# A gated RWKV-6 layer: the output gate's projection as three fp16 products, with new order lists on all engines

## The chip, the core and the metric

The kernel runs on one core of a Trainium2 chip. The metric is the device time of one execution in microseconds (us), as the median of three runs. TensorE does matrix products, VectorE, ScalarE and GpSimd do elementwise work, and SyncE issues transfers; in the profile they are PE, DVE, ACT, POOL and SP.

## The reference

For each of 16 sequences of 512 tokens with 256 channels, the layer does this (cut to what matters):

```python
xn = layernorm(x)
delta = shifted(xn) - xn
xp = tanh((xn + delta * mu0) @ W_x0.T)               # rank 5 x 32
mus = einsum('blnr,hnr->blnh', xp, W_x2) + x_bias    # five mixes: r, w, k, v, g
r, w, k, v = projections of xn + delta * mus[i]
g = (xn + delta * mu_g) @ W_g.T                      # the product that the change touches
o = rwkv6_scan(r, k, v, -exp(w), bonus)              # recurrence over the tokens
o = groupnorm(o) * silu(g)
s = o @ W_o.T
h = gelu(xn @ binarize(w1).T + b1)                   # the feed-forward, 256 -> 1024 -> 256
out = x + s * silu(h @ binarize(w2).T + b2)
```

## The kernel before

Channels lie on the 128 partitions, tokens along the free axis; one sequence is one "row" of the program, 16 in all. Three rows are in flight. In the loop body they are called A (just loaded, in its layer norm and feed-forward), F (in its projections) and K (in its scan and output). A step is a small function such as `ffn1(row, m)`; it waits on semaphores, does its instructions and increments a semaphore. Each of the five engines has an order written out by hand: a list `first`, a list `body` that a hardware loop runs 13 times, and a list `last`. An engine works through its own list strictly in turn, so a step that waits holds up all behind it on that engine.

The steps that the prediction speaks of, by engine:

- TensorE: `x_transpose` (L1356), `ffn1` (64 matmuls of 128x512 a row in fp16 with `ffn2`: the activations are split in a high and a low half), `mix_rank` (fp16, three products), `mus` (five a row), `w_rank`, `w_proj`, `r_proj`, `k_proj`, `v_proj`, `g_proj` (fp32, four 512-column matmuls a row, which the profile records as eight), `diagonal`, `level` 0 to 5 (64x64 matmuls of the scan), `k_transpose`, `updates`, `attend_states`, `attend` 0 and 1, `o_transpose` 0 and 1 (L1560), `o_proj`, `s_transpose` (L1573).
- VectorE: `mix` (L952, reads the output of `mus` and frees its PSUM), `r_step` (L1028), `select` (L1015, one after each level), `ln_stats_step` (L887 to L896), `states`, `spread` (L1050), `o_variance`, `o_normalise`, `shift` (L909), `diagonal_out` (L1000), `residual` (L1086).
- ScalarE: `x_out` (L415), `x_high` (L420), `gelu` (L430), `expand` (L447), `k_out` (L493), `v_out` (L498), `o_square` (L515), `z_out` (L532).
- GpSimd: `h_low` (L729), `mix_sum` (L740, writes the projection's input y into one of the two halves of `yy`), `diagonal_in` (L756), `k_step` (L722), `x_low` (L763), `o_power` 0 and 1 (L770).

`x_low` is what `ffn1(A, 0)` waits for; it runs behind `o_power(K, 1)` in GpSimd's list:

```python
def x_low(n, p, _):
    pool.wait_ge(xnT_ready, n)
    pool.wait_ge(xh_ready, n)
    pool.tensor_tensor(xl[:, :, :], xnT[:, :, 1:T + 1], xh[:, :, :], ALU.subtract)\
        .then_inc(xl_ready, 1)
```

`front_ps` (two PSUM banks) is shared by `mix_rank`, all `mus` and all projections, so each of them waits until the one before has been read. `v_out` frees it for `g_proj`, `k_out` for `mus(F, 4)`, and `mix(F, 3)` for `k_proj`.

## Time and profile before

| | us |
|---|---|
| median of 3 runs | 851.38 (849.2 to 852.19) |
| the profiled execution | 850.88 |
| its span, first to last instruction | 849.1 |
| PE busy | 772.2 (91%) |
| DVE busy | 670.1 (79%) |
| ACT busy | 663.4 (78%) |
| POOL busy | 528.8 (62%) |
| mean granted TensorE clock | 0.982 of full speed |

The span is the profiled execution on the core; 1.8 us of the execution's time lie around it. Busy time of PE is the union of its matmuls. A record of a 512-column fp16 matmul is 0.38 us long, but the next one starts about 0.216 us later: the records overlap, and the prediction counts from start to start.

### The profile page before, as it was taken

Reading aid. Unit: us, or ns where it says so; the run is one execution under the profiler, and the core shown is the slowest. Engines: PE = TensorE matmul, PEld = TensorE weight load, DVE = VectorE, ACT = ScalarE, POOL = GpSimd, SP = SyncE. Lnnn points to the kernel's source line nnn. Section 1 sums busy time; section 2 is a strip of 40 time slices with the busy share of each in tenths; the row PEclk is TensorE's granted clock in tenths of the full one; section 3 lists DMA queues with packets and bytes.
Section 4 is the critical chain, followed back from the end, with each engine's and each line's share of the span. In section 5 each row is a group of like instructions: output and inputs, shape, how many; then the busy total and the mean of one; then the engine's idle time right before and its main releaser. Section 6 shows DMA issues by size and latency. Waiting matters only on the chain. (4 is left out here: it accounts for less than half of the span.)

```text
span 849.1 us, 23630 instructions
## 1 busy us (share of the span) xinstructions
PE 772.2 (91%) x8608; PEld 441.1 (52%) x8608; DVE 670.1 (79%) x1173; ACT 663.4 (78%) x1094; POOL 528.8 (62%) x393
## 2 busy tenths in 40 slices
PE   1879999999999999999999999999999999998755
PEld 0334645556464555656465565646455465645443
DVE  4967778878888788888888887898878888887553
ACT  5768787897978789797878879787887979786432
POOL 2657658486675848577575857756584766757321
PEclk9999999999999999999999999999999999999958
DMA  9201012030200203030020303012020302101100
GB/s 328 85 2 51 2 37 66 1 101 0 74 25 18 81 3 96 0 98 1 23 76 7 92 0 99 0 40 59 11 88 0 99 0 63 36 16 59 38 15 25
DMA packets 41115, 40.60 MB, mean 48 GB/s; under 512 B 6400, under 2 KB 39936, under 8 KB 40576
## 3 DMA queue, kind: packets, MB, share of 16 engines
q1 hardware_dynamic: 40512, 36.05, 14.1%
...
## 5 line engine op out<-in xcount | busy, mean ns | idle before, releaser
L729 POOL TENSOR_TENSOR hl<-hf,hh 128x512 f16<-128x512 f32 x128 | 153.8, 1206 | 93.2 <-ACT hf L430 91.7
L447 ACT ACTIVATE Rx<-RK 32x256 f32<-32x256 f32 x384 | 160.5, 418 | 14.3 <-PE back_ps L1346 4.9
L740 POOL TENSOR_TENSOR yy<-yt,xnT 128x1024 f32<-128x1024 f32 x80 | 160.4, 2006 | 2.6 <-DVE yt L952 2.5
L952 DVE SCALAR_TENSOR_TENSOR yt<-front_ps,xb_s,delta 128x512 f32<-128x512 f32 x160 | 112.8, 747 | 33.0 <-PE front_ps L1346 30.5
L430 ACT ACTIVATE hh<-hid_ps,b_s,alpha 128x512 f16<-128x512 f32 x128 | 99.3, 775 | 31.4 <-PE hid_ps L1346 24.3
L770 POOL TENSOR_TENSOR rs<-ss,minus_half 128x8 f32<-128x8 f32 x32 | 68.6, 2157 | 81.9 <-DVE ss L1059 81.9
L1015 DVE COPY_PREDICATED PT<-masks_s,back_ps 128x512 f32<-128x512 uint8 x96 | 87.2, 908 | 34.4 <-PE back_ps L1346 32.3
L1346 PE MATMUL hid_ps<-xh,sign 128*128 128x512 f16 x256 | 98.1, 383 | 12.4 <-POOL xl L763 7.8
L1346 PE MATMUL ffn_ps<-hh,sign 128*128 128x512 f16 x256 | 97.9, 382 | 1.3 <-POOL hl L729 1.3
L430 ACT ACTIVATE hf<-hid_ps,b_s,alpha 128x512 f32<-128x512 f32 x128 | 98.7, 771 | 0.0
L1346 PE MATMUL hid_ps<-xl,sign 128*128 128x512 f16 x256 | 98.0, 383 | 0.0
L1346 PE MATMUL ffn_ps<-hl,sign 128*128 128x512 f16 x256 | 97.5, 381 | 0.0
L1346 PEld LDWEIGHTS back_ps<-Rx,RK 64*64 64x64 f32 x3072 | 55.6, 137 | 58.0 <-issue 58.0
L1346 PE MATMUL back_ps<-Rx,RK 64*64 64x64 f32 x3072 | 68.3, 227 | 15.2 <-DVE PT L1015 13.3
L722 POOL TENSOR_TENSOR RK<-RK,D 128x256 f32<-128x256 f32 x80 | 53.9, 674 | 36.8 <-PE back_ps L1346 36.7
L756 POOL TENSOR_TENSOR PT<-ident_q,p 128x1024 f32<-128x1024 f32 x16 | 30.6, 1912 | 62.0 <-DVE p L1000 62.0
L1346 PE MATMUL back_ps<-og,wo_s 128*128 128x512 f32 x128 | 60.7, 619 | 3.3 <-DVE og L1073 3.3
L1028 DVE TENSOR_TENSOR RK<-RK,D 128x256 f32<-128x256 f32 x80 | 54.7, 684 | 7.7 <-ACT Rx L447 7.7
L1346 PE MATMUL front_ps<-wv_s,yy 128*128 128x256 f32 x256 | 58.0, 380 | 2.2 <-issue 1.5
L1346 PE MATMUL front_ps<-yy,wg_s 128*128 128x512 f32 x128 | 57.8, 594 | 1.4 <-ACT vf L498 1.4
L408 ACT ACTIVATE xt<-xt,offset,rstd 128x256 f32<-128x256 f32 x64 | 33.2, 590 | 27.7 <-DVE offset L902 27.7
L1346 PE MATMUL front_ps<-xps,wx_s 128*128 128x512 f16 x160 | 47.5, 378 | 7.3 <-issue 3.0
...
## 6 DMA issues: line engine op xcount, KB each, us to landing
...
xps<-xph SPq DMA_DIRECT2D x128, 32.0 KB, 1.9
xps<-xpl SPq DMA_DIRECT2D x128, 32.0 KB, 1.9
...
```

The lines of the kernel that those rows point to most:

```text
L408: last = act.activation(xt[:, c, :], xt[:, c, :], ACT.Identity, bias=offset[:, c:c + 1], scale=rstd[:, c:c + 1])
L430: act.activation(dst[:, m % 2, :], hid_ps[:, m % 2, :], ACT.Gelu, bias=b1_s[:, m:m + 1], scale=alpha1[:, m:m + 1]).then_inc(done, 1)
L447: last = act.activation(dst, src, ACT.Copy)
L722: pool.tensor_tensor(early, early, decay_of(l, 1), ALU.mult).then_inc(k_upd, 1)
L729: pool.tensor_tensor(hl[:, m % 2, :], hf[:, m % 2, :], hh[:, m % 2, :], ALU.subtract)\
L740: pool.tensor_tensor(yy[:, o % 2, :].rearrange("p (a t) -> p a t", a=HB), yt[:, o % 2, :].rearrange("p (a t) -> p a t", a=HB), xnT[:, :, 1 ...
L756: pool.tensor_tensor(PT[:, :, :], ident_q[:, :].unsqueeze(1).to_broadcast([P, CH, Q]), p0[:, :].unsqueeze(2).to_broadcast([P, CH, Q]), ALU ...
L770: pool.tensor_tensor(rs[:, half], ss[:, half], minus_half[:, half], ALU.pow)\
L952: last = dve.scalar_tensor_tensor(yt[:, o % 2, a * T:(a + 1) * T], front_ps[:, a * T:(a + 1) * T], xb_s[:, a, k:k + 1], delta[:, a, :], AL ...
L1015: dve.copy_predicated(dst, msk, src).then_inc(sel_done, 1)
L1028: dve.tensor_tensor(late, late, decay_of(l, 0), ALU.mult).then_inc(r_upd, 1)
L1346: last = pe.matmul(dst, a, b, start=start and k == 0, stop=stop and k == len(pairs) - 1, skip_group_check=True)
```

## The change

Four things. `g_proj` takes y and the weights in two fp16 halves each and does three products (high by high, low by high, high by low) in twelve matmuls in place of four in fp32. y's high half is written by a new step of ScalarE, `yg_high`, the low half by a new step of GpSimd, `yg_low`; the weights are split once by VectorE in `scale_gn`. `g_proj` waits for `ygl_ready` where it waited for `y_ready`. And the order lists of all five engines are new, with the loop body cut at another place: rows' steps that stood at the end of one turn of the body now stand at the start of the next.

```diff
+        wg_h = sb("wg_h", [P, HB, VD], F16)
+        wg_l = sb("wg_l", [P, HB, VD], F16)
+        ygh = sb("ygh", [P, HB, T], F16)
+        ygl = sb("ygl", [P, HB, T], F16)
...
+            def yg_high(n, p, _):
+                act.wait_ge(y_ready, NMU * p + 5)
+                wait(act, g_psum, p)
+                act.activation(ygh[:, :, :].rearrange("p a t -> p (a t)"), yy[:, 0, :], ACT.Copy)\
+                    .then_inc(ygh_ready, 1)
...
-                used = (w1_psum, r_psum, k_psum, v_psum, g_psum)
+                used = (w1_psum, r_psum, k_psum, v_psum, ygl_ready)
...
+            def yg_low(n, p, _):
+                pool.wait_ge(ygh_ready, n)
+                wait(pool, g_psum, p)
+                pool.tensor_tensor(ygl[:, :, :].rearrange("p a t -> p (a t)"), yy[:, 0, :],
+                                   ygh[:, :, :].rearrange("p a t -> p (a t)"), ALU.subtract).then_inc(ygl_ready, 1)
...
             def scale_gn(n, p, _):
                 dve.wait_ge(const_loaded, 16 * len(loads))
+                dve.tensor_copy(wg_h[:, :, :], wg_s[:, :, :]).then_inc(wg_high, 1)
+                dve.wait_ge(wg_high, 1)
+                dve.tensor_tensor(wg_l[:, :, :], wg_s[:, :, :], wg_h[:, :, :], ALU.subtract)
...
             def g_proj(n, p, _):
                 pe.wait_ge(v_ready, n)
-                pe.wait_ge(y_ready, NMU * p + 5)
+                pe.wait_ge(ygl_ready, n)
+                once(pe, gn_ready, n)
                 for a in range(HB):
-                    last = project(front_ps[:, a * T:(a + 1) * T], wg_s[:, :, a * P:(a + 1) * P], 4)
+                    cols = slice(a * P, (a + 1) * P)
+                    last = mm(front_ps[:, a * T:(a + 1) * T],
+                              [(w[:, k, cols], y[:, k, :]) for k in range(HB)
+                               for w, y in ((wg_h, ygh), (wg_l, ygh), (wg_h, ygl))])
```

Of the order lists, two places. First TensorE in the loop body, from the end of `attend(K, 1)` to `ffn1(A, 0)`. Before:

```order
L1356 MATMUL hid_ps<-ident_s,xt 128x128 x8
L1346 MATMUL ffn_ps<-hh,sign 128x512
L1346 MATMUL ffn_ps<-hl,sign 128x512
L1346 MATMUL ffn_ps<-hh,sign 128x512
L1346 MATMUL ffn_ps<-hl,sign 128x512
L1346 MATMUL front_ps<-yy,wg_s 128x512 x4
L1560 MATMUL back_ps<-ident_s,on 128x128 x4
```

Then follow `ffn2(F, 7)`, the other `o_transpose` and `ffn1(A, 0)`. In the changed kernel the stretch begins ahead of `attend(K, 1)` and reads:

```order
L1386 MATMUL hid_ps<-ident_s,xt 128x128 x8
L1376 MATMUL back_ps<-vf,PT 64x64 x16
```

Behind these two come eight `ffn_ps` matmuls (`ffn2(F, 6)` and `ffn2(F, 7)`), the twelve of `g_proj`, of which the last three are shown, and then:

```order
L1376 MATMUL front_ps<-ygh,wg_h 128x512
L1376 MATMUL front_ps<-ygh,wg_l 128x512
L1376 MATMUL front_ps<-ygl,wg_h 128x512
L1594 MATMUL back_ps<-ident_s,on 128x128 x8
L1376 MATMUL hid_ps<-xh,sign 128x512
L1376 MATMUL hid_ps<-xl,sign 128x512
```

What moved: `attend(K, 1)` changed places with `x_transpose(A)`, `ffn2(F, 7)` went from behind `o_transpose(K, 0)` to ahead of `g_proj`, and the two `o_transpose` now follow each other. The set of steps between the end of `attend(K, 0)` and `ffn1(A, 0)` is the same.

Second GpSimd in the loop body, from `x_low(A)` to `mix_sum(A, 0)`, which gives the input of `w_rank`. Before:

```order
L763 TENSOR_TENSOR xl<-xnT,xh 128x1024
L727 ISA
L729 TENSOR_TENSOR hl<-hf,hh 128x512
L727 REGISTER_ALU
L729 TENSOR_TENSOR hl<-hf,hh 128x512
L756 TENSOR_TENSOR PT<-ident_q,p 128x1024
L714 ISA
L722 TENSOR_TENSOR RK<-RK,dF 128x256
L736 ISA
L740 TENSOR_TENSOR yy<-yt,xnT 128x1024
```

In the changed kernel:

```order
L764 TENSOR_TENSOR ygl<-yy,ygh 128x1024
L793 TENSOR_TENSOR rs<-ss,minus_half 128x8 x2
L786 TENSOR_TENSOR xl<-xnT,xh 128x1024
L744 ISA
L746 TENSOR_TENSOR hl<-hf,hh 128x512
L744 REGISTER_ALU
L746 TENSOR_TENSOR hl<-hf,hh 128x512
L779 TENSOR_TENSOR PT<-ident_q,p 128x1024
L731 ISA
L739 TENSOR_TENSOR RK<-RK,dF 128x256
L744 REGISTER_ALU
L746 TENSOR_TENSOR hl<-hf,hh 128x512
```

Next is `mix_sum(A, 0)`. What moved: `h_low(A, 2)` now stands ahead of `mix_sum(A, 0)`, where it stood behind it and `k_step(F, 1)`; and `yg_low(F)` is new ahead of the `o_power` pair. On TensorE `ffn2(A, 2)` went ahead of `level(F, 1)` and `w_rank(A)`, and `ffn1(A, 4)` behind `w_rank(A)`. In the later part of the body `ffn1(F, 6)`, which stood between `k_transpose(K)` and `mus(F, 4)`, now stands ahead of `level(K, 5)`:

```order
L1376 MATMUL back_ps<-Rx,RK 64x2x32 x16
L1473 REGISTER_ALU
L1376 MATMUL front_ps<-yy,wk_s 128x512 x2
L1535 REGISTER_ALU
L1538 MATMUL back_ps<-ident_s,RK 128x128 x4
L1376 MATMUL front_ps<-xps,wx_s 128x512 x2
L1376 MATMUL back_ps<-vf,Kt 32x64 x28
```

So `mus(F, 4)` (fourth matmul row) follows `k_transpose` at once. On ScalarE `x_out(A)` stands between the two `o_square`, and `z_out(F)` ahead of `x_high(A)`, where it stood behind `g_tanh` and `o_affine`. On VectorE `ln_stats_step(A)` stands ahead of `select(K, 4)` and `mix(F, 3)`, where it stood behind `select(K, 5)`.

In the list `first`, VectorE does `alpha_out` before `split_xp` and `centre_wv` after `masks_in`, and TensorE does `ffn2(ROW0, 6)` and `ffn2(ROW0, 7)` ahead of `g_proj(ROW0)`. In `last`, `ffn2` steps of the last row stand elsewhere between the levels.

## Rows read from the trace of the kernel before

**Rows 1.** Busy time by engine of one turn of the loop and its two stretches

```profile
core 0: us, PE busy (x) PEld busy (x) DVE busy (x) ACT busy (x) POOL busy (x), PEclk, DMA share, GB/s
404.87:453.79 48.92, 47.31 (x539) 27.19 (x540) 40.77 (x73) 40.78 (x69) 33.06 (x24) 1.00 0.14 43
396.34:404.87 8.53, 8.17 (x72) 5.11 (x68) 5.67 (x10) 7.56 (x12) 6.53 (x3) 1.00 0.00 0
```

**Rows 2.** Timeline of PE: start, length, what, idle before with releaser

```profile
404.87 0.38 PE L1346 MATMUL hid_ps<-xh,sign 128*128 128x512 f16 x1 [0.36 <-issue]
...
406.59 3.60 PE L1346 MATMUL back_ps<-og,wo_s 128*128 128x512 f32 x8
...
421.22 1.08 PE L1346 MATMUL front_ps<-yy,ww_s 128*64 128x256 f32 x8
422.86 0.69 PE L1346 MATMUL back_ps<-Rx,RK 64*64 64x64 f32 x32 [0.55 <-DVE PT L1015]
...
433.16 1.98 PE L1346 MATMUL front_ps<-yy,wk_s 128*128 128x512 f32 x4
434.97 0.60 PE L1504 MATMUL back_ps<-ident_s,RK 128*128 128x128 f32 x4
...
436.27 0.59 PE L1346 MATMUL front_ps<-xps,wx_s 128*128 128x512 f16 x2
...
443.05 1.09 PE L1346 MATMUL back_ps<-Sx,RK 64*64 64x128 f32 x28
444.29 2.08 PE L1346 MATMUL back_ps<-vf,PT 64*64 64x64 f32 x64
446.31 1.09 PE L1356 MATMUL hid_ps<-ident_s,xt 128*128 128x128 f32 x8
...
448.10 3.60 PE L1346 MATMUL front_ps<-yy,wg_s 128*128 128x512 f32 x8
451.53 0.60 PE L1560 MATMUL back_ps<-ident_s,on 128*128 128x128 f32 x4
```

**Rows 3.** Timeline of POOL

```profile
402.70 2.06 POOL L763 TENSOR_TENSOR xl<-xnT,xh 128x1024 f16<-128x1024 f32 x1
...
416.24 1.90 POOL L756 TENSOR_TENSOR PT<-ident_q,p 128x1024 f32<-128x1024 f32 x1 [3.59 <-DVE p L1000]
...
419.09 1.99 POOL L740 TENSOR_TENSOR yy<-yt,xnT 128x1024 f32<-128x1024 f32 x1
...
435.76 1.14 POOL L729 TENSOR_TENSOR hl<-hf,hh 128x512 f16<-128x512 f32 x1
...
447.16 4.50 POOL L770 TENSOR_TENSOR rs<-ss,minus_half 128x8 f32<-128x8 f32 x2 [4.73 <-DVE ss L1059]
```

**Rows 4.** Timeline of ACT

```profile
405.23 1.44 ACT L532 ACTIVATE zh<-ffn_ps,b_s,alpha 128x512 f32<-128x512 f32 x2
...
435.17 0.60 ACT L493 ACTIVATE rkF<-front_ps 128x512 f32<-128x512 f32 x1 [0.71 <-PE front_ps L1346]
...
448.77 1.04 ACT L420 ACTIVATE xh<-hid_ps 128x1024 f16<-128x1024 f32 x1
```

**Rows 5.** Timeline of DVE

```profile
413.88 0.69 DVE L1086 TENSOR_TENSOR xres<-back_ps,xres 128x512 f32<-128x512 f32 x1
...
435.89 1.04 DVE L896 TENSOR_SCALAR var_eps<-meanvar 128x4 f32<-128x4 f32 x1
...
440.47 2.48 DVE L1050 COPY Sx<-St 32x448 f32<-32x448 f32 x4
```

**Rows 6.** PE near the start: a long wait in row 0, and row 1's first feed-forward step

```profile
47.76 3.57 PE L1346 MATMUL front_ps<-yy,wk_s 128*128 128x512 f32 x4 [3.12 <-DVE yt L952]
...
64.32 0.38 PE L1346 MATMUL hid_ps<-xh,sign 128*128 128x512 f16 x1
```

**Rows 7.** Busy time and granted clock behind that wait, and late in the kernel

```profile
47.70:51.20 3.50, 3.44 (x5) 1.36 (x6) 0.92 (x2) 0.00 (x0) 2.86 (x2) 0.53 0.00 0
784.00:804.00 20.00, 15.90 (x199) 9.53 (x197) 11.80 (x22) 8.86 (x16) 4.55 (x3) 1.00 0.07 27
```

More of the change, by code:

```diff
@@ L1176, in first @@
                 do(take, ROW0)
-                do(r_step, ROW0, 0)
-                do(decays, ROW0, range(1, 4))
-                do(bonus_in, ROW0)
+                do(scale_gn, ROW0)
                 do(shift, ROW1)
@@ L1183, in first @@
                 do(y0_low, ROW1)
+                do(decays, ROW0, range(1, 4))
+                do(bonus_in, ROW0)
+                do(decays, ROW0, range(4, 7))
+                do(r_step, ROW0, 0)
+                do(split_xpw, ROW1)
                 do(diagonal_out, ROW0)
-                do(decays, ROW0, range(4, 7))
-                do(split_xpw, ROW1)
                 do(split_xp, ROW1)
+                do(mix, ROW1, 0)
                 do(r_step, ROW0, 1)
-                do(mix, ROW1, 0)
                 do(select, ROW0, 0)
@@ L1251, in body @@
                 do(spread, K)
-                do(ln_offset, A)
-                do(decays, F, range(1, 4))
                 do(bonus_in, F)
-                do(z_silu, K)
                 do(o_variance, K, 0)
-                do(take, F)
                 do(o_variance, K, 1)
@@ L1714, in body @@
                 do(mus, A, 1)
-                do(ffn1, A, 4)
+                do(ffn2, A, 2)
                 do(level, F, 1)
-                do(w_rank, A)
-                do(level, F, 2)
-                do(mus, A, 2)
-                do(ffn2, A, 2)
-                do(ffn1, A, 5)
-                do(w_proj, A)
-                do(level, F, 3)
-                do(r_proj, A)
-                do(level, F, 4)
-            def last():
+            def last():
+                do(ffn1, ROWZ, 4)
+                do(w_rank, ROWZ)
+                do(ffn2, ROWZ, 3)
+                do(mus, ROWZ, 2)
+                do(ffn1, ROWZ, 5)
+                do(level, ROWY, 2)
+                do(ffn1, ROWZ, 6)
+                do(w_proj, ROWZ)
+                do(level, ROWY, 3)
+                do(r_proj, ROWZ)
+                do(level, ROWY, 4)
                 do(mus, ROWZ, 3)
-                do(ffn2, ROWZ, 3)
+                do(ffn2, ROWZ, 4)
                 do(level, ROWY, 5)
@@ L1734, in last @@
                 do(updates, ROWY)
+                do(ffn1, ROWZ, 7)
+                do(ffn2, ROWZ, 5)
                 do(v_proj, ROWZ)
-                do(ffn1, ROWZ, 6)
                 do(attend_states, ROWY)
@@ L1749, in last @@
                 do(level, ROWZ, 0)
-                do(ffn1, ROWZ, 7)
-                do(ffn2, ROWZ, 5)
+                do(ffn2, ROWZ, 6)
                 do(level, ROWZ, 1)
```

422 lines of the change are left out of this document (217 added, 205 removed).

## The prediction

> **What bounds the kernel now.** I read the busy shares over one turn of the loop first. A turn is 48.92 us, from one `ffn1(A, 0)` to the next; PE is busy for 47.31 of it, DVE and ACT for 40.8, POOL for 33.1, at full clock [rows 1]. So PE looks like the bound, with 1.61 us idle a turn. Then I read PE's timeline for where those waits lie, and the timelines of POOL, ACT and DVE around them for what would wait next if PE had less to do. The reader is to see that two stretches of the turn are already fixed by chains through other engines, and PE is merely nearly as long as they are.
>
> Call a the end of `attend(K, 0)` and b the start of `ffn1(A, 0)`. `attend` 0 and 1 take 444.29 to 446.31 together, so a is at 445.30 [rows 2]; b is at 404.87 + 48.92 = 453.79 [rows 1, 2]. So a to b is 8.49 us, and b to the next a 40.43.
>
> The first chain, from a to b: `o_square`, `o_variance`, then the pair `o_power` on POOL starts at 447.16, 1.86 after a, and takes 4.50; `x_low` takes 2.06 and begins right behind it (402.70 in the turn before), and `ffn1` starts 0.11 after its end, which is 404.76 [rows 2, 3]. 1.86 + 4.50 + 2.06 + 0.11 = 8.53, which is the whole stretch. PE sat idle for 0.36 us there [rows 2]: its work is 8.1.
>
> The second chain: `residual(K, 0)` at 413.88, then `diagonal_out`, `diagonal_in` at 416.24, `k_step`, `mix_sum(A, 0)` at 419.09 to 421.08, and `w_rank` at 421.22 [rows 2, 3, 5]. It too arrives just in time.
>
> **The change part by part.**
>
> *g's product.* Before, `g_proj` runs from 448.10 to 451.53: 3.43 us [rows 2]. After it is twelve fp16 matmuls. Eight of that size take 406.59 - 404.87 = 1.72, so 0.215 each [rows 2], and twelve 2.58. PE's work falls by 0.85 a row, 13.6 over 16 rows.
>
> *The splits.* `yg_high` should cost ACT 1.04 as `x_high` (same elements and output type) [rows 4], `yg_low` should cost POOL 2.0 as `x_low` or `mix_sum` [rows 3]. ACT has 8.1 and POOL 15.9 us idle a turn [rows 1]. POOL waited 4.73 us ahead of the `o_power` pair [rows 3], and that is where `yg_low` goes; I find it done some 2.5 us before `o_power` is wanted. I take nothing for it on the path. Without that cover it would cost 2.0 a row. Splitting the weights is about 1 us of DVE, once.
>
> *From a to b in the new order.* The steps on PE are the same ones, so its work is 8.1 - 0.85 = 7.3. The chain: `o_square(K, 0)` still follows a at once, so `o_power` starts at a + 1.9, the pair ends at a + 6.4. Meanwhile ACT has `x_out` (from a + 1.15), `o_square(K, 1)` (2.15), `v_out` (to 3.6), then `z_out`, which now waits for `ffn2(F, 7)`, over at a + 3.85: 3.85 + 1.44, then `x_high` 1.0, at a + 6.25 [rows 4]. So `x_low` cannot start before a + 6.3 by either way, and b stays at a + 8.5. The 0.85 us come back as a wait: I expect 1.1 to 1.4 us of idle in two pieces, before the second `o_transpose` (`o_normalise(K, 1)` needs the second `o_power`) and before `ffn1(A, 0)`. Worth of the product in this stretch: zero.
>
> *From b to `w_rank`.* Same steps on PE before and after by count (an `ffn2` for an `ffn1`). `s_transpose(K, 0)` ends at b + 8.6 both times, `residual(K, 0)` is over at b + 9.7 (413.88 + 0.69 - 404.87) [rows 2, 5]. After it come `split_xpw` 0.7, small decays 0.6 and `diagonal_out` 0.2, so `diagonal_in` at b + 11.2, against 416.24 - 404.87 = 11.37 before [rows 3]. From its start to that of `mix_sum(A, 0)` it was 2.85 [rows 3]; now `h_low(A, 2)` stands between, 1.14 more [rows 3]. So `mix_sum(A, 0)` starts at 11.2 + 2.85 + 1.14 = 15.2, ends at 17.2, and `w_rank` starts at b + 17.3. Before it was 421.22 - 404.87 = 16.35 [rows 2]. Loss: 0.95.
>
> *From `w_rank` to `mus(F, 4)`.* Before, 436.27 - 421.22 = 15.05, with waits of 0.55 and some smaller ones, 0.9 in all [rows 2]. The 0.55 was `level` 2 on `select` 1, and with `mus` and two feed-forward steps ahead of it now that wait goes. But `ffn1(F, 6)` no longer stands between `k_transpose` and `mus(F, 4)`. `k_proj` ends at 434.97, and `k_out`, which frees its PSUM, at 435.77, so `mus` can start 0.9 after `k_proj` [rows 2, 4]; `k_transpose` fills 0.44 of it, and 0.46 is a new wait. PE's own work is 14.15, so 14.6 + 0.1 = 14.7. `mus(F, 4)` at b + 32.0, against 31.4 before (436.27 - 404.87). Net loss 0.6 to 0.7.
>
> *To the next a.* From `mus(F, 4)` through `mix`, `states` and `spread` (over at 442.95) to `attend_states` at 443.05 is 6.78 [rows 2, 5]; nothing in this chain is shorter now. So the loss of 0.7 stays, and a turn is 49.6.
>
> *A neighbour of this.* `ln_stats_step` now comes ahead of `select(K, 4)` and `mix(F, 3)`, on which `level` 5 and `k_proj` wait. Its last instruction took 1.04 us at 435.89 and ended with POOL's `h_low` (435.76 + 1.14 = 436.90) [rows 3, 5]; behind a `mix_sum` of 1.99 it could take that long. Alone it would be some 0.2. By my count POOL is in `mix_sum(A, 2)` then, but frees it in time for `mix(F, 3)`. I take 0 for it; the bounds are 0 and 0.7 a row. The Trainium skill, "SBUF — State Buffer", section "SBUF: two separate sides", says that VectorE in a two-port mode and GpSimd hold one pair of ports as an exclusive lock for a whole instruction; this trace agrees, with the 1.04 that ends with `h_low`. By it I would expect the 0.7 whenever a long GpSimd step starts first.
>
> *Start and end.* In row 0 `k_proj` waited 3.12 us for `mix(ROW0, 3)` and then ran at half clock, 3.4 us [rows 6, 7]. The new `first` has the same VectorE load ahead of it, except that `alpha_out` comes early; I find `k_proj` about 1.2 us earlier, and `ffn1` of row 1, which was at 64.32 [rows 6], about 2.4 earlier, the rest being the shorter product. Bounds: 0 and 4. At the end the last rows' `g_proj` and a better filled `o_transpose` give 0.3 to 1; I take 0.5.
>
> *Sum*: 14 turns (row 1 to row 15, each from `ffn1` 0 to `ffn1` 0) by 0.7 is +9.8; -2.4, -0.5: +6.9. On the profiled 850.88, which is 0.5 below the median, that is 857.8; I say 858.
>
> **Rivals.**
>
> *PE's work decides after all (faster).* If the chain from a to b were shorter than the row says, or slid (an earlier a on the side of `attend_states`), the 0.85 would be kept. For it: PE is 97% busy and everything else 83% or less [rows 1]. Against: the chain's four pieces sum to the stretch within 0.04. It decides from the point where `x_low` starts before a + 5.5. With the full 0.85 a row the time is 850.9 - 13.6 = 837; with half a microsecond a row, 14 x 0.5 + 2.9 = 9.9 less, 841. Chance 0.24.
>
> *The waits add up further.* The port lock, 0.7 more a turn, or `select` and `r_step` held likewise: 1.3 a turn, 18.2 - 2.9 = +15: 866. Chance 0.16.
>
> *No difference.* If `h_low(A, 2)` costs the chain only part of its length, a turn loses 0.2, and the start pays for it: 851. Chance 0.10.
>
> *The clock.* TensorE fell to 0.53, the 1.2 GHz level, only behind the 3.12 us wait; between 784 and 804, with PE busy for 15.9 of 20, it stayed at 1.00 [rows 6, 7]. The new waits are at most 1.4. So I give 0.03 within the second rival; half clock for a few microseconds a turn would be above 880. The Trainium skill, "TensorE: Matmul & The Clock Gate", section "HAM oscillation — how this bites in real kernels", warns of such idling in each iteration.
>
> **How the numbers follow.** My forecast, +0.4 to +1.0 a turn, has 0.50 and its own range is 853 to 862. The range of 842 to 868 leaves out some 0.2: most of the faster case's lower part and the tail of the second rival. About 0.3% (2.6 us) is what a measurement of this kernel can tell. Below 848.8: 0.24. Within: 0.10. Above 853.9: 0.66.
>
> **What would show it.** In the profile after: the turn (say `o_transpose` to `o_transpose`) at 49.6; `g_proj` from start to next start 2.58; PE idle ahead of `ffn1(A, 0)`, released by `x_low`, near 0.8, and ahead of the second `o_transpose`, by `o_normalise`, near 0.5; `w_rank` waiting for `mix_sum`; a wait of 0.46 ahead of `mus(F, 4)`, on `k_out`; `yg_low` never the releaser of `g_proj`; PE busy about 8 to 14 us less in all. I am wrong if `x_low` starts earlier than a + 6.3, or `w_rank` at less than b + 16.5.

## The result, and the profile after

The changed kernel takes 886.58 us, median of 4 runs (882.92 to 890.32), against 851.27 for the kernel before: 1.0421 times the time, 95% interval 1.0383 to 1.0459. That is slower, as forecast in sign, and outside the range of 842 to 868. The profiled execution has a span of 886.2 us, against 849.1.

One turn and its stretch from the end of `attend(K, 0)` (a) to `ffn1(A, 0)` (b), the same view as [rows 1]:

```profile
408.68:417.40 8.72, 7.68 (x72) 4.65 (x69) 4.98 (x8) 7.13 (x10) 6.61 (x4) 1.00 0.00 0
417.40:468.81 51.41, 47.12 (x543) 26.72 (x544) 40.52 (x73) 41.51 (x70) 35.98 (x25) 1.00 0.14 41
```

A turn is 51.41 us in place of 48.92: +2.49, where +0.7 was forecast. The reader is to see that TensorE has no more work: it is busy for 47.12 us in place of 47.31, and idle for 4.29 in place of 1.61. GpSimd is 2.9 us busier, with `yg_low`, and still has 15.4 us idle. TensorE's timeline of that turn, as [rows 2] (start, length, operation, idle before it and its releaser):

```profile
412.52 0.38 PE L1376 MATMUL front_ps<-ygh,wg_h 128*128 128x512 f16 x1
...
415.11 1.37 PE L1594 MATMUL back_ps<-ident_s,on 128*128 128x128 f32 x8
...
434.23 0.60 PE L1376 MATMUL front_ps<-xps,wx_s 128*128 128x512 f16 x2 [2.30 <-DMA xps<-xpl]
...
436.41 0.87 PE L1376 MATMUL front_ps<-yy,ww_s 128*64 128x256 f32 x6
...
451.08 0.59 PE L1376 MATMUL front_ps<-xps,wx_s 128*128 128x512 f16 x2 [0.34 <-ACT rkF L500]
```

`g_proj` takes 415.11 - 412.52 = 2.59 us. The largest wait of the turn is new: 2.30 us ahead of `mus(A, 1)`, for the transfers of `xpl` that `stack` makes. The waits of TensorE from row 1 to row 15 (in all, how often, the longest):

```profile
PE front_ps L1376 <- DMA xps<-xpl: 30.1, 14, 2.3
PE hid_ps L1376 <- issue: 12.9, 14, 0.9
PE back_ps L1376 <- DVE xres L1113: 7.0, 15, 1.1
PE front_ps L1376 <- ACT rkF L500: 5.1, 15, 0.3
```

Why the transfers are late is read from VectorE, GpSimd and SyncE's queue in that stretch:

```profile
427.92 0.61 DVE L1021 TENSOR_TENSOR D<-D 128x32 f32<-128x32 f32 x3
428.93 0.17 DVE L1027 COPY p<-back_ps 128x16 f32<-128x16 f32 x1 [0.41 <-issue]
429.33 2.31 DVE L967 TENSOR_TENSOR xpl<-xpt,xph 128x512 f16<-128x512 f32 x1 [0.22 <-issue]
```

```profile
429.19 1.90 POOL L779 TENSOR_TENSOR PT<-ident_q,p 128x1024 f32<-128x1024 f32 x1 [1.86 <-DVE p L1027]
431.05 1.29 POOL L739 TENSOR_TENSOR RK<-RK,dF 128x256 f32<-128x256 f32 x1
...
433.42 2.17 POOL L757 TENSOR_TENSOR yy<-yt,xnT 128x1024 f32<-128x1024 f32 x1
```

```profile
427.19 0.40 SPq L367 DMA_DIRECT2D out_y<-xres  x1
428.21 0.38 SPq L345 DMA_DIRECT2D xt<-in_x  x1
428.77 1.19 SPq L361 DMA_DIRECT2D xps<-xph  x2
431.67 1.14 SPq L361 DMA_DIRECT2D xps<-xpl  x2
```

`diagonal_out` (`p`) now stands ahead of `split_xp` (`xpl`) on VectorE. It frees GpSimd's `diagonal_in`, which starts 0.14 us before `split_xp`; `split_xp` takes 2.31 us, ends behind `diagonal_in`, and the first transfers of `xpl` are issued at 431.67, right behind it. In the kernel before it stood ahead of `diagonal_out` and took 0.69:

```profile
414.87 0.69 DVE L940 TENSOR_TENSOR xpl<-xpt,xph 128x512 f16<-128x512 f32 x1 [0.30 <-ACT xpt L463]
```

TensorE's clock, in the turn whose `mus(A, 1)` is due at 485.6:

```profile
484.00:486.00 2.00, 0.36 (x2) 0.21 (x3) 2.00 (x3) 0.82 (x2) 2.00 (x2) 1.00 0.18 49
486.00:488.00 2.00, 2.00 (x38) 1.18 (x35) 2.00 (x4) 1.95 (x5) 1.00 (x1) 0.73 0.18 49
488.00:490.00 2.00, 2.00 (x20) 0.82 (x12) 1.34 (x2) 1.28 (x2) 1.58 (x2) 0.50 0.20 53
490.00:492.00 2.00, 2.00 (x11) 0.90 (x10) 0.31 (x1) 1.77 (x5) 2.00 (x2) 0.92 0.21 58
```

Behind that wait the granted clock falls to 0.50, the 1.2 GHz level, and by these rows stays there for some 3.4 us. It happened in 3 of the 14 turns, which are 52.71 or 52.72 long: 3.9 us in all. In the kernel before no turn between row 0 and the last rows has it.

From `ffn1` of row 1 (61.72, before 64.32) to that of row 15 (781.22, before 747.17) the kernel loses 36.6 us: 2.6 in the first two turns together, 2.5 in each of the other twelve, and these 3.9. Behind `ffn1` of row 15 it loses 3.1 more; ahead of row 1 it wins 2.6. That is the difference of the spans, 37.1.

### The profile page after: what moved, and what is told of

The parts are those of the page before. It is cut to its first block and busy times, and to the rows that moved or that the text cites. A ratio compares the mean times of both kernels' runs of the same rounds, so it can differ in the third digit from the quotient of the medians.

```text
span 886.2 us, 23939 instructions
## 1 busy us (share of the span) xinstructions
PE 771.5 (87%) x8672; PEld 434.8 (49%) x8672; DVE 674.4 (76%) x1175; ACT 674.3 (76%) x1110; POOL 570.9 (64%) x409
## 5 line engine op out<-in xcount | busy, mean ns | idle before, releaser
L757 POOL TENSOR_TENSOR yy<-yt,xnT 128x1024 f32<-128x1024 f32 x80 | 162.9, 2036 | 2.8 <-DVE yt L979 2.8
L793 POOL TENSOR_TENSOR rs<-ss,minus_half 128x8 f32<-128x8 f32 x32 | 64.2, 2010 | 45.1 <-DVE ss L1086 45.1
L1376 PE MATMUL front_ps<-xps,wx_s 128*128 128x512 f16 x160 | 48.1, 382 | 38.7 <-DMA xps<-xpl 30.1
L1376 PEld LDWEIGHTS back_ps<-Rx,RK 64*64 64x64 f32 x3072 | 56.2, 139 | 50.5 <-issue 50.5
L739 POOL TENSOR_TENSOR RK<-RK,D 128x256 f32<-128x256 f32 x80 | 56.7, 709 | 34.7 <-PE back_ps L1376 34.6
L1055 DVE TENSOR_TENSOR RK<-RK,D 128x256 f32<-128x256 f32 x80 | 44.7, 559 | 17.4 <-ACT Rx L454 17.4
L528 ACT ACTIVATE on<-back_ps 128x512 f32<-128x512 f32 x32 | 19.1, 597 | 48.0 <-PE back_ps L1376 48.0
L1084 DVE TENSOR_REDUCE ss<-on 128x8 f32<-128x512 f32 x32 | 22.0, 686 | 44.1 <-ACT on L528 44.0
```

The costliest lines, as they stand in the source:

```text
L739: pool.tensor_tensor(early, early, decay_of(l, 1), ALU.mult).then_inc(k_upd, 1)
L757: pool.tensor_tensor(yy[:, o % 2, :].rearrange("p (a t) -> p a t", a=HB), yt[:, o % 2, :].rearrange("p (a t) -> p a t", a=HB), xnT[:, :, 1 ...
L793: pool.tensor_tensor(rs[:, half], ss[:, half], minus_half[:, half], ALU.pow)\
L1055: dve.tensor_tensor(late, late, decay_of(l, 0), ALU.mult).then_inc(r_upd, 1)
L1084: dve.tensor_reduce(ss[:, half], on[:, half, :], AX_X, ALU.add).then_inc(ss_ready[b], 1)
L1376: last = pe.matmul(dst, a, b, start=start and k == 0, stop=stop and k == len(pairs) - 1, skip_group_check=True)
```

## The experiments

Turns are given from one `spread` to the next in the middle rows, without those that had the clock fall. All ratios are against the kernel before, run on the same chip; times of kernels run at different times are compared by them.

| kernel | us | ratio, 95% interval | turn, us |
|---|---|---|---|
| before | 851.27 | 1 | 48.90 |
| changed | 886.58 | 1.0421, 1.0383 to 1.0459 | 51.41 |
| e1_splitxp_first | 876.12 | 1.0294, 1.0277 to 1.0311 | 50.98 |
| e2_fp32_g_new_order | 894.17 | 1.0512, 1.0483 to 1.0542 | 51.75 |
| e3_product_old_order | 866.87 | 1.0195, 1.0175 to 1.0216 | 49.80 |
| e4_diag_first_in_before | 878.36 | 1.0325, 1.0308 to 1.0342 | 50.97 |
| e5_product_offset_early | 870.76 | 1.0239, 1.0220 to 1.0257 | 50.10 |
| e6_low_on_vector | 852.83 | 1.0041, 1.0022 to 1.0061 | 48.75 |
| e7_product_offset_low_vector | 869.86 | 1.0233, 1.0215 to 1.0251 | 49.67 |
| e8_new_order_three_swaps | 899.29 | 1.0584, 1.0565 to 1.0603 | 52.02 |
| e9_product_offset_gpsimd | 867.51 | 1.0197, 1.0180 to 1.0214 | 49.81 |
| e10_product_low_vector_head | 860.13 | 1.0120, 1.0102 to 1.0138 | 49.05 to 49.31 |
| e11_new_order_stack_early | 881.45 | 1.0358, 1.0340 to 1.0375 | 51.35 |
| e12_yg_low_on_vector | 863.02 | 1.0149, 1.0121 to 1.0177 | 49.18 |
| e13_new_order_load_ahead | 879.16 | 1.0344, 1.0316 to 1.0373 | 51.02 |
| e14_new_order_decays_ahead | 873.25 | 1.0272, 1.0244 to 1.0300 | 50.55 |
| e15_yg_low_halves | 854.67 | 1.0048, 1.0035 to 1.0062 | 49.07 |
| e16_new_order_ffn2_behind | 874.71 | 1.0285, 1.0270 to 1.0301 | 50.60 |
| e17_low_vector_fp32_head | 849.35 | 0.9991, 0.9983 to 1.0000 | 48.74 |

### The order of two steps on VectorE

The theory is the one read above: `split_xp` is held behind `diagonal_in`. The rival is that the product, or the rest of the new order, costs the time. e1 undoes the one swap in the changed kernel:

```diff
 body, VectorE of the changed kernel
-                do(diagonal_out, K)
                 do(split_xp, F)
+                do(diagonal_out, K)
```

> The changed kernel with one swap in VectorE's loop body: split_xp(F) ahead of diagonal_out(K), as before the change. Theory A (diagonal_out lets GpSimd start diagonal_in, which holds the ports that split_xp needs; split_xp takes 2.31 us in place of 0.69 and mus(A, 1) waits 2.30 us for the transfers behind it): split_xp 0.7 us, that wait under 0.6 us; but w_rank then waits for mix_sum(A, 0), so a turn falls only from 51.41 to about 50.8, the time to about 878. Theory B (the transfers are late because of SyncE's queue, not of split_xp): the wait stays near 2 us and the time near 886. Theory C (all of the 2.3 us is on the path): a turn of 49.4, 858 us.

e4 gives the kernel before the changed kernel's order of these steps (small decays, `diagonal_out`, `split_xp`), and changes nothing else:

```diff
 body, VectorE of the kernel before
-                do(split_xp, A)
                 do(decays, F, range(4, 7))
                 do(diagonal_out, F)
+                do(split_xp, A)
                 do(mix, A, 0)
```

> The kernel before with one swap in VectorE's loop body: decays 4 to 6 and diagonal_out(F) ahead of split_xp(A). Theory A (port clash with diagonal_in): split_xp grows from 0.69 to about 2.3 us, mus(A, 1) waits near 2 us, and a turn grows by 1.5 to 2.1 us: 870 to 879. Theory B (no clash): split_xp stays 0.7 us and comes 1.3 us later; a turn grows by at most 0.4: below 857.

VectorE in e1, then in e4, then the two largest waits of TensorE in e4:

```profile
427.16 0.69 DVE L967 TENSOR_TENSOR xpl<-xpt,xph 128x512 f16<-128x512 f32 x1 [0.64 <-issue]
427.77 0.17 DVE L1027 COPY p<-back_ps 128x16 f32<-128x16 f32 x1
```

```profile
427.43 0.17 DVE L1000 COPY p<-back_ps 128x16 f32<-128x16 f32 x1 [0.85 <-PE back_ps L1346]
427.73 2.40 DVE L940 TENSOR_TENSOR xpl<-xpt,xph 128x512 f16<-128x512 f32 x1
```

```profile
PE front_ps L1346 <- DMA xps<-xpl: 22.9, 12, 1.9
PE back_ps L1346 <- DVE PT L1015: 6.6, 12, 0.6
```

In e4 `split_xp` takes 2.40 in place of 0.69, and the kernel before gets 3.2% slower, 2.07 us a turn. The hold is shown in both kernels: ahead of `diagonal_out` the step takes 0.69, behind it 2.31 or 2.40. The 2.07 are not the hold alone: `split_xp` also starts 1.36 later (11.36 behind b in place of 10.00), as `diagonal_out` first waits 0.85 for TensorE, and no run separates the two.

Undoing the swap in the changed kernel wins 10 us, not 30, as theory A of e1 said: the wait of `mus(A, 1)` falls from 2.30 to 0.6 to 1.2, and no turn but one has the clock fall any more. In its place TensorE waits 0.61 for `p0` ahead of `level(F, 0)` and 0.29 for `mix_sum` ahead of `w_rank`, since `diagonal_out` now stands behind `split_xp` and `diagonal_in` starts at b + 12.61 in place of b + 11.79. Either order of the two steps makes one of two chains late. The turn only falls by 0.43.

### The product and the order apart

e2 is the changed kernel with the fp32 `g_proj` of the kernel before and no split:

```diff
-                pe.wait_ge(ygl_ready, n)
-                once(pe, gn_ready, n)
+                pe.wait_ge(y_ready, NMU * p + 5)
...
-                do(yg_high, F)
...
-                do(yg_low, F)
```

> The changed kernel's order lists with g's projection in fp32 as before, without yg_high, yg_low and the weight split. Theory A (the stretch from attend(K, 0) to ffn1(A, 0) is set by the chain through o_power and x_low, so the shorter product is worth nothing there): within 4 us of the changed kernel, 882 to 890. Theory B (the product's 0.85 us a row counts): 13 us slower, 899. Theory C (the two split steps themselves cost time on ScalarE and GpSimd): faster than 882.

e3 is the kernel before with the product and its splits alone:

```diff
 body of ScalarE, then of GpSimd
                 do(gelu, F, 7)
+                do(yg_high, F)
                 do(ln_apply, A)
...
                 do(h_low, F, 7)
+                do(yg_low, F)
                 do(o_power, K, 0)
```

> The kernel before, with its own order lists, and only the three-product g_proj with yg_high (behind gelu(F, 7)) and yg_low (behind h_low(F, 7)) put in. Theory A (chain through o_power and x_low sets the stretch): a turn stays at 48.9 +- 0.3, time 847 to 856. Theory B (PE's work decides): a turn of 48.1, time 838. Theory C (the split steps delay others): above 856.

So the slowdown is the new order's: it is there without the product (e2, 1.0512). e2's 894 us lie between theory A and theory B. In the new order the product with its splits is worth 51.75 - 51.41 = 0.34 us a turn, and one clock fall fewer (e2 has four). From a to b e2 has 8.71 us and the changed kernel 8.72: in this stretch the product is worth nothing, as forecast. The 0.34 lie behind b, where VectorE is earlier with the shorter product: `split_xp` starts at b + 11.93, in e2 at b + 12.27. In the old order the product is worth less than nothing, as theory C of e3 said: +0.90 a turn, and the first rows take 5.8 us longer (the `spread` of row 0 at 103.20 in place of 97.44; TensorE ran at 0.51 there from 63 to 69). VectorE and GpSimd in e3 tell why:

```profile
453.34 1.67 DVE L929 SCALAR_TENSOR_TENSOR offset<-meanvar,rstd 128x4 f32<-128x4 f32 x1
```

```profile
452.86 2.12 POOL L764 TENSOR_TENSOR ygl<-yy,ygh 128x1024 f16<-128x1024 f32 x1
458.68 1.98 POOL L793 TENSOR_TENSOR rs<-ss,minus_half 128x8 f32<-128x8 f32 x1 [3.70 <-DVE ss L1086]
```

`ln_offset`, 4 columns wide and 0.16 us long in the kernel before, takes 1.67: it ends with `yg_low`. `ln_apply`, `x_transpose` and `o_square` behind it are late, and `o_power` starts 3.0 us behind a in place of 1.86.

### Taking `ln_offset` out of the way

e5 puts it earlier on VectorE; e9 works out offset on GpSimd, behind `ln_power`:

```diff
 e5, body of VectorE
                 do(mix, F, 4)
+                do(ln_offset, A)
                 do(states, K)
                 do(spread, K)
-                do(ln_offset, A)
 e9, ln_power on GpSimd (ln_offset leaves VectorE)
+                pool.wait_ge(ln_rstd, n)
+                pool.tensor_tensor(offset[:, :], nmean[:, :], rstd[:, :], ALU.mult).then_inc(offset_ready, 1)
```

> The kernel before with the three-product g_proj and its two y splits alone, and in VectorE's list of one turn ln_offset(A) ahead of states(K) and spread(K), so that it is done before GpSimd begins yg_low. Theory A (the loss of the product alone is the held port: ln_offset took 1.67 us behind yg_low's 2.12, so ln_apply, x_transpose, o_square and o_power all ran late): ln_offset takes about 0.16, ln_apply starts right behind yg_high, o_power starts about 1.9 us behind the end of attend, and the end of attend to ffn1(A,0) is about 8.5 us again in place of 9.13. The turn is then within 0.3 us of the 48.92 of the kernel before, which is 847 to 856. If the 0.85 us that the products save on TensorE is worth nothing because that stretch is set by o_power and x_low, it is 851 give or take 2. Theory B (the two split steps cost by their own length, wherever ln_offset stands): the turn stays at 49.8 and the time at 864 to 869.

> The kernel before with the product and its two y splits alone, and offset worked out on GpSimd right behind ln_power (VectorE gives it the negated mean in the step of var_eps), so that VectorE has no small two-source operation left that a split can hold. Theory A (the 0.88 us a turn that the product alone lost is ln_offset held 1.67 us behind yg_low; with ln_offset ahead of states the held 1.07 us came onto the chain states, spread, attend_states instead): with it gone from VectorE the turn is 48.2 to 49.0 in place of 49.80, and the time 850 to 858, since the first rows still cost 5.8 us more than before for the split of the weights and a late ln_apply. Theory B (yg_low holds whatever VectorE does next, wherever ln_offset stands): the turn stays at 49.6 or above, 863 or more.

VectorE in e5, then in e9:

```profile
450.85 1.07 DVE L929 SCALAR_TENSOR_TENSOR offset<-meanvar,rstd 128x4 f32<-128x4 f32 x1
```

```profile
452.78 2.48 DVE L1075 COPY Sx<-St 32x448 f32<-32x448 f32 x4
455.30 2.12 DVE L1019 TENSOR_TENSOR D<-dF 128x256 f32<-128x256 f32 x1
```

Neither repair wins anything. In e5 `o_power` starts 1.95 behind a and a to b is 8.54 again, as theory A said, but `ln_offset` now takes 1.07 behind `h_low`, and that stands ahead of `states` and `spread`: `attend_states` waits 1.07 more, the turn is 50.1 and the time outside both ranges. In e9 `yg_low` holds the first decay instead: 2.12 in place of 0.42. Theory B gives the time. But not every instruction beside a GpSimd one is held: each of the 64 copies `Sx<-St` of the kernel before, with one input, takes 0.61 or 0.62, though GpSimd was working beside 57 of them. The two instructions that `yg_low` held have two inputs in SBUF each.

e12 (with the repairs of the next part in it) moves `yg_low` to VectorE; e15 leaves it on GpSimd in two halves:

```diff
 e12, body of VectorE
-                do(z_silu, K)
+                do(yg_low, F)
...
                 do(shift, A)
+                do(z_silu, K)
 e15, yg_low on GpSimd
+                for a in range(HB):
+                    last = pool.tensor_tensor(ygl[:, a, :], yy[:, 0, a * T:(a + 1) * T], ygh[:, a, :], ALU.subtract)
```

> The three-product kernel with x_low on VectorE, offset on GpSimd and the repaired first rows (turn 49.05 to 49.31), with yg_low moved from GpSimd to VectorE, where z_silu(K) stood, and z_silu(K) behind shift. Theory A (what that kernel still lost to the fp32 one with x_low on VectorE is VectorE held 2.12 us on the first decay behind GpSimd's yg_low, so o_variance and o_power came a microsecond late): the decay takes 0.42 again, o_power starts about 1.9 to 2.5 us behind attend(K,0), o_proj(K) starts 0.6 to 1.2 us sooner, the turn is 47.9 to 48.5 and the time 836 to 846, the fastest of all. Theory B (the products cost as much as they save wherever yg_low stands, VectorE now being 1.23 us fuller): the turn stays at 48.7 or above, 850 or more.

> The three-product kernel with x_low on VectorE, offset on GpSimd and the repaired first rows, with GpSimd's yg_low cut into two halves of half the length, and x_low of rows 0 and 1 on GpSimd again. Theory A (a GpSimd operation holds VectorE for at most its own length, so two short ones hold the first decay about 1.1 us less): the first decay takes 0.9 to 1.5 us in place of 2.12, o_power starts up to 1 us sooner, the turn is 48.2 to 48.7 in place of 49.05 to 49.31 and the time 842 to 850. Theory B (the halves are held one behind the other and VectorE gets the port no sooner, or the next chain, VectorE from o_variance to y0_low, is full in any case): the turn stays at 48.9 or above and the time at 852 to 860.

TensorE's largest wait in e12, then VectorE and GpSimd in e15:

```profile
PE back_ps L1374 <- DVE og L1090: 12.5, 12, 1.0
```

```profile
446.90 1.16 DVE L1024 TENSOR_TENSOR D<-dF 128x256 f32<-128x256 f32 x1
448.10 1.39 DVE L1024 TENSOR_TENSOR D<-D 128x128 f32<-128x128 f32 x2
```

```profile
446.62 2.46 POOL L766 TENSOR_TENSOR ygl<-yy,ygh 128x512 f16<-128x512 f32 x2
```

In both the turn is theory B's. In e12 the decay took 0.42 again, but VectorE's 1.23 for `yg_low`, with `z_silu` now ahead of `o_gate`, made `o_proj` wait 1.0 for `og`. In e15 each half held decays: 1.16 and 1.39 in place of 0.42 and 0.55. The two engines take turns, and the sum of the holds (1.58) is hardly less than the one of 1.70 before the cut. Of the 2.8 us that its profiled span is shorter than e10's (852.9 against 855.7), 1.9 come from the first rows.

### `x_low` on VectorE

These kernels take `x_low` off GpSimd, so that the chain that sets a to b gets shorter. e6 is the fp32 kernel before, e7 the kernel e5, each with this edit; e10 is e7 with e9's offset and two steps of the first rows moved (the split of the weights behind `mix(ROW0, 4)`, `ln_apply(ROW1)` ahead of `yg_high(ROW0)`); e17 is e6 with `x_low` of rows 0 and 1 left on GpSimd.

```diff
+            def x_low(n, p, _):
+                dve.wait_ge(xnT_ready, n)
+                dve.wait_ge(xh_ready, n)
+                dve.tensor_tensor(xl[:, :, :], hid_ps[:, :, :], xh[:, :, :], ALU.subtract)\
+                    .then_inc(xl_ready, 1)
...
-                do(shift, A)
                 do(o_normalise, K, 0)
+                do(x_low, A)
                 do(o_normalise, K, 1)
+                do(shift, A)
```

> The kernel before, fp32 g_proj, with x_low moved from GpSimd behind the two o_power to VectorE, where it reads the fresh transpose in PSUM and the high half, between the two o_normalise; shift stands behind the second o_normalise. Theory A (from the end of attend to ffn1(A,0) the kernel before is set by o_power 4.50 and x_low 2.06 on GpSimd, not by TensorE's work): o_power takes about 3.4 for two without shift beside it, ffn1(A,0) starts by TensorE's own pace at about 7.5 to 8.1 us behind attend in place of 8.53; with fp32 g_proj TensorE's own work in that stretch is nearly all of it, so only 0.3 to 0.6 us a turn are won: 842 to 848. Theory B (VectorE, now 1.2 us fuller, becomes late with y0 or split_xpw and gives it back): mix_rank or mus wait for it and the time is 851 to 860.

> The three-product g_proj with its y splits in the order of the kernel before, ln_offset early, and x_low on VectorE between the two o_normalise with shift behind them: the first and the second repair together. Theory A (the 0.85 us that the products save on TensorE is hidden behind the GpSimd chain of o_power and x_low, and counts once that chain is shorter): this kernel is faster than the one with x_low on VectorE and the fp32 g_proj by 0.5 to 0.9 us a turn, 7 to 12 us in all: 832 to 840. Theory B (the products save nothing even then, since the next chain, o_transpose, og and o_proj or VectorE, ends last): it is within 3 us of that kernel.

> The same with x_low on VectorE between the two o_normalise and shift behind them, and in the first rows the split of the weights behind mix(ROW0,4) and ln_apply(ROW1) ahead of yg_high(ROW0). Against the kernel that has x_low on VectorE and the fp32 g_proj (turn 48.75), theory A (the products save TensorE 0.85 us and that is worth something once GpSimd's chain and the held offset are gone): a turn of 47.9 to 48.4 and 836 to 846 in all, the fastest so far. Theory B (the saving is hidden by a chain that does not run over g_proj): 48.7 and 849 to 855.

> The kernel before, fp32 g_proj, with x_low on VectorE between the two o_normalise from row 2 on, and x_low of rows 0 and 1 on GpSimd as in the kernel before. The kernel that had all of them on VectorE had a turn of 48.75 (before 48.90) and first rows 3.3 us longer. If the first rows are as long as before and the turn stays at 48.75, it is 847 to 850, within 0.5% of before and perhaps just faster; if the longer start has another reason, 851 to 854.

One turn of e6 and one of e10 (columns as [rows 1]):

```profile
445.00:493.75 48.75, 47.49 (x540) 27.11 (x539) 40.87 (x74) 40.80 (x68) 30.18 (x23) 1.00 0.15 43
```

```profile
449.19:498.25 49.06, 47.16 (x542) 26.59 (x543) 42.08 (x74) 41.81 (x71) 32.49 (x26) 1.00 0.15 43
```

The stretch from a to b, in e6 and then in e7:

```profile
398.99:407.01 8.02, 8.02 (x72) 5.15 (x68) 6.61 (x10) 7.04 (x12) 3.58 (x2) 1.00 0.00 0
```

```profile
410.67:417.85 7.18, 7.18 (x75) 4.81 (x72) 6.47 (x10) 6.49 (x10) 3.58 (x2) 1.00 0.00 0
```

With `x_low` off GpSimd, the wait ahead of `ffn1(A, 0)` is gone in e6 (a to b is 8.02 in place of 8.54), of which 0.15 a turn is left at the end, since `o_proj`, `s_transpose` and `mix_rank` behind it wait for VectorE: theory B. The first rows took 3.3 us more in e6; with these mended e17 has a turn of 48.74 and 849.35 us, 0.9991 times the kernel before: the only one not slower, and by an amount that hardly tells.

With the product on top, a to b is 7.18 in e7, and in e12 too: TensorE never waits there, and the product is worth its 0.84 in this stretch, as theory A said. The turn gets longer all the same, as b to the next a grows by more: by 1.81 in e7, where `o_proj` waits 0.52 for `og` and `attend_states` 1.07 behind the held `ln_offset`, and by 1.26 in e12, where `o_proj` waits 1.0 for `og`. In e10 the held decay makes `o_power` start at a + 3.2, and a to b is 8.18. So e7, e10 and e12 all miss theory A's time, and e7 and e10 theory B's as well. No kernel here has the product without either a step held by `yg_low` or its 1.23 us on VectorE; whether the 0.84 could be kept without them stays open.

### The rest of the new order

> The changed kernel with split_xp(F) ahead of diagonal_out(K) and two things more: split_xp and diagonal_out stand at the end of the turn's VectorE list ahead of the loop end, with decays 4 to 6 behind them in the next turn, and GpSimd's h_low(A,2) stands behind mix_sum(A,0). Theory A (what is left of the loss behind the first swap is three waits in the stretch from ffn1(A,0) to w_rank: mus(A,1) 0.74 us for its transfers, level 0 0.61 for p0, w_rank 0.29 for mix_sum): these fall to under 0.4 together, the turn goes from 50.98 to 49.5 to 50.0 and the time from 876 to 855 to 863. Theory B (the new order is long for another reason, such as the later residual that diagonal waits for or the stretch behind attend): the waits go elsewhere and the time stays at 871 to 877.

> The changed kernel with split_xp(F) ahead of diagonal_out(K), and SyncE's list of the kernel before: stack(A) in the turn's end ahead of store(K), not behind store, the loop end and load_x. Theory A (in the new order the 16 transfers of the stack start 11.37 us behind ffn1(A,0) in each kernel with that list, in place of 9.26, because they queue behind store's wait and load_x, and share the DMA engines with load_x's 512 KB; that is the 0.74 us wait of mus(A,1) and was the 1.85 us wait in the kernel with three swaps): the first issue comes at about 10.2 us behind ffn1(A,0), mus(A,1) waits under 0.2, the turn is 50.0 to 50.4 in place of 50.98 and the time 862 to 869. Theory B (split_xp alone sets it): the wait stays at 0.7 and the time at 874 to 878.

> The changed kernel with split_xp(F) ahead of diagonal_out(K), and on SyncE load_x(A) ahead of store(K), so that the loop's turn begins with the stack and x's 512 KB are in long before. Theory A (in the new order the stack's transfers are late by the load_x issue ahead of them and slowed by its bytes; with x still loaded early nothing is late on VectorE's statistics, which is what the last form of the list lost): the stack's first issue comes 10.6 to 10.9 us behind ffn1(A,0), mus(A,1) waits under 0.3 in place of 0.74, the turn is 50.4 to 50.8 and the time 866 to 874. Theory B (GpSimd's order cannot use an earlier mus(A,1)): the wait goes to h_low in front of ffn2 and the turn is 51.0 or more.

> The same, and decays(F,4 to 6) ahead of residual(K,1), where VectorE sat idle 0.70 us for s_transpose, in place of behind split_xpw at the loop's end. Theory A (the rest of the loss between ffn1(A,0) and w_rank is split_xp and diagonal_out standing behind three decays): p0 is ready 0.6 us sooner, the 0.61 us wait of level(F,0) falls under 0.2, and the turn is 49.8 to 50.4, the time 858 to 867. Theory B (diagonal's wait for the residual, 0.38, grows by what is moved ahead of it, or mix_sum and h_low on GpSimd end last there): the turn moves by less than 0.2.

> The changed kernel with split_xp first, load_x ahead of store, the decays ahead of the residual (turn 50.55), and two things more: on TensorE ffn2(A,2) behind w_rank(A), as in the kernel before, and on GpSimd h_low(A,2) behind mix_sum(A,0). Theory A (what TensorE still waits for there is GpSimd's row of diagonal_in, k_step, h_low and mix_sum, which the new order reads too early): the wait of ffn2 for h_low (0.66) and of w_rank for mix_sum (0.27) both fall under 0.1, the turn is 49.5 to 50.0 and the time 854 to 864. Theory B (GpSimd's row itself ends last, whatever stands in it): the waits move to level 1 or w_rank and the turn stays at 50.3 or above.

All five are the kernel e1 with more moved; e14 contains e13, and e16 contains e14. The edits, each by its list:

```diff
 e8, VectorE (and mix_sum(A, 0) ahead of h_low(A, 2) on GpSimd)
                 do(split_xpw, A)
-                do(decays, F, range(4, 7))
+                do(split_xp, A)
+                do(diagonal_out, F)
 next turn:      do(mix, F, 0)
+                do(decays, K, range(4, 7))
 e11, SyncE
                 do(load_x, A)
-                do(stack, F)
                 do(load_residual, K)
+                do(stack, A)
                 do(store, K)
 e13, SyncE
-                do(load_x, A)
                 do(stack, F)
                 do(load_residual, K)
+                do(load_x, A)
                 do(store, K)
 e14, e13 and on VectorE
+                do(decays, F, range(4, 7))
                 do(residual, K, 1)
 e16, e14, and on TensorE (and on GpSimd as e8)
                 do(w_rank, F)
+                do(ffn2, F, 2)
```

e8 made it worse, outside both ranges. Its VectorE, and below it the transfers issued from 433 to 440 (line, how many, KB each, median us to landing), show two causes:

```profile
433.55 0.69 DVE L967 TENSOR_TENSOR xpl<-xpt,xph 128x512 f16<-128x512 f32 x1 [0.47 <-ACT xpt L470]
434.16 0.17 DVE L1027 COPY p<-back_ps 128x16 f32<-128x16 f32 x1
434.70 1.41 DVE L979 SCALAR_TENSOR_TENSOR yt<-front_ps,xb_s,delta 128x512 f32<-128x512 f32 x2 [0.37 <-PE front_ps L1376]
436.03 3.06 DVE L1021 TENSOR_TENSOR D<-D 128x32 f32<-128x32 f32 x3
```

```profile
xt<-in_x SPq DMA_DIRECT2D x1, 512.0 KB, 4.6
xps<-xph SPq DMA_DIRECT2D x6, 32.0 KB, 2.3
xps<-xpl SPq DMA_DIRECT2D x4, 32.0 KB, 2.5
```

The three small decays, 0.60 to 0.61 elsewhere, took 3.06 behind `k_step` and `mix_sum`, with `r_step` and `level` 1 behind them: the hold had only moved. And `mus(A, 1)` waited 1.85 for transfers of an `xpl` that was ready at 434.24: the first two of `xpl` were issued from b + 12.6 and landed 3.2 and 3.0 us later (the page of the changed kernel has 1.9 as the median), beside the 512 KB of `x`, issued 0.56 us ahead of the stack's first transfer. In the changed kernel, e1 and e8 alike the stack's first issue comes 11.37 us behind b, queued behind `store`, the loop end and `load_x`; before it was 9.26.

e11 takes the old queue: first issue at b + 10.23, and the wait of `mus(A, 1)` is gone, as expected. But `load_x` now comes behind the stack and the store, 22.4 us behind b (10.8 in e1), VectorE's statistics wait 0.84 for it, and the turn is longer than in e1, outside both ranges. e13 issues `load_x` hardly sooner than e11 does, 22.1 us behind b; the statistics still wait 0.5 for x. The wait of `mus(A, 1)` is gone there too, and the turn stays at e1's, theory B: `ffn2` waits 1.0 for `h_low(A, 2)`. So to bring the stack forward wins nothing by itself. e14 gives 0.47 a turn by the decays: level 0's wait is gone, and `ffn2` waits 0.66; its 50.55 miss theory A's range by 0.15. It keeps e13's late load, and there it does cost something. VectorE's wait for x in e14:

```profile
DVE stats L914 <- DMA xt<-in_x: 9.5, 11, 1.0
```

`mix(F, 3)` stands behind these statistics, and `k_proj` waits 0.3 to 0.5 for it, which it does not in e1. e16 moves `ffn2(A, 2)` back behind `w_rank`, and nothing is won, theory B: `w_rank` comes at b + 16.8, 1.06 sooner, of which 0.86 is the `ffn2` that stood ahead of it, but from there to `mus(F, 4)` it is 16.0 us in place of 14.9. The waits go to `mix_sum` (0.7) and `mix` (up to 1.2).

## Why the prediction was wrong

- **`g_proj`**: 2.58 forecast, 2.59 measured. That the 0.85 us are worth nothing from a to b was right (8.72 with the product, 8.71 without). The pair `o_power` ended at a + 6.36, as forecast, though otherwise made up: it began at a + 1.70, was split by 0.47, and its second half took 2.54 beside `shift`. b came at a + 8.72, not 8.5, as `x_high` ended at a + 6.40, `x_low` waited 0.18 for it and began at a + 6.54. Forecast waits of 1.1 to 1.4: 0.93 ahead of `ffn1(A, 0)` by the view, and some 0.5 within the 1.37 us of the eight transposes. GpSimd in that stretch:

```profile
410.38 1.65 POOL L793 TENSOR_TENSOR rs<-ss,minus_half 128x8 f32<-128x8 f32 x1 [1.36 <-DVE ss L1086]
412.50 2.54 POOL L793 TENSOR_TENSOR rs<-ss,minus_half 128x8 f32<-128x8 f32 x1 [0.47 <-DVE ss L1086]
415.22 2.08 POOL L786 TENSOR_TENSOR xl<-xnT,xh 128x1024 f16<-128x1024 f32 x1 [0.18 <-ACT xh L427]
```

- **From b to `w_rank`: the step that failed.** Forecast b + 17.3, measured 436.41 - 417.40 = 19.01; before 16.35. I walked the chain through `residual`, `diagonal_out`, `diagonal_in`, `h_low` and `mix_sum`, and left out the other one, `split_xp`, `stack`, `mus(A, 1)`, which the new list had put behind `diagonal_out`. It ended last: `split_xp` at 2.31 in place of 0.69 and a wait of 2.30. e1 and e4 show that the swap makes this wait. The chain I did walk was late as well: `diagonal_in` at b + 11.79, not 11.2, with 0.41 us of VectorE's idle time at the loop's end; `k_step` took 1.29 in place of 1.03 and `mix_sum` 2.17 in place of 1.99. It ended at 433.42 + 2.17, b + 18.19, so that by itself it would have put `w_rank` at b + 18.3. Of the 1.7 us missed, 1.0 was thus in the chain I walked, and 0.7 came from the one I left out. e1 mends only the second and makes the first later still, so its `w_rank` comes at b + 18.62. With the load and the decays moved too (e14) it comes at b + 17.84, still 0.5 behind the forecast.
- **The neighbour**: the Trainium skill, "SBUF — State Buffer", section "Who interferes with whom", says that a VectorE operation with two inputs in SBUF can be blocked by a GpSimd one until it finishes. The trace agrees, at other places than the one I tried it on: `var_eps` at the end of `ln_stats_step` took 0.63 us, where it had taken 1.04, and cost nothing on the path (0 taken), while `split_xp`, which the new list sets right behind the step that frees `diagonal_in`, took 2.31. My second rival had the lock, but put it on `var_eps`, `select` and `r_step` at 1.3 a turn, and stopped at 866. I tested the rule on one instruction and did not ask it of each pair that the new lists put side by side.
- **From `w_rank` to `mus(F, 4)`**: 14.7 forecast, 451.08 - 436.41 = 14.67 measured; the new wait 0.46 forecast, 0.34 measured, on `k_out`. **To the next a**: 9.01 against 9.03 before. Right both.
- **The splits**: `yg_low` never released `g_proj`, as forecast. It took 2.62 in the turn read above, not 2.0, and was done 1.36 before `o_power`, not 2.5. "I take nothing for it on the path" was luck of this order, not of the cover I named: in the old order the product with the same `yg_low` costs 0.90 a turn (e3). That it cannot be hidden by GpSimd's idle time alone, since it blocks VectorE, was not in the working.
- **The clock**: I gave it 0.03 because the new waits would be at most 1.4. The wait was 2.3, and 3 of 14 turns fell to 1.2 GHz behind it, 3.9 us. I had also read too little: the clock fell not only behind the 3.12 us wait. In the last rows of the kernel before it fell at 808.8, right behind a wait of 1.59 us, and stayed down:

```profile
810.00:828.00 18.00, 10.62 (x208) 7.83 (x209) 8.53 (x18) 5.94 (x11) 3.25 (x5) 0.50 0.00 1
```

- **Start and end**: `k_proj` of row 0 at 46.57 (1.2 sooner, as forecast) and `ffn1` of row 1 at 61.72 (2.6 sooner, forecast 2.4). At the end I took 0.5 won; behind `ffn1` of row 15 the kernel lost 3.1.

```profile
46.57 1.92 PE L1376 MATMUL front_ps<-yy,wk_s 128*128 128x512 f32 x4
...
61.72 0.38 PE L1376 MATMUL hid_ps<-xh,sign 128*128 128x512 f16 x1 [0.93 <-issue]
```

- **TensorE's busy time** fell by 0.7 us in all (772.2 to 771.5), not by 8 to 14: in a turn by 0.19 [rows 1], while the starts show the 0.84. The records seem to carry short waits as busy, as in the 1.37 above; starts are to be compared, not sums.

The sum: a to b +0.2, b to `w_rank` +2.66, from there -0.4, is +2.5 a turn. Twelve turns of that are 30.1; the first two turns add 2.6, the clock 3.9, the end 3.1, and the start takes off 2.6: 37.1.

What stays open: the last 1.6 us a turn of the new order (e14, e16 at 50.6). Some 0.3 to 0.5 of it is the wait of `k_proj` behind the late load that e13 brought in, and no run has e14 with the load left early. Two waits of TensorE were never moved: 0.38 for the residual ahead of `diagonal`, which the kernel before does not have, and 0.34 on `k_out` ahead of `mus(F, 4)`. None of these experiments brought the middle turns below 50.5.
